# Moving the preparation of the next group of rows to the end of the step in a fused attention and expert kernel

## The diff under test

ScalarE's `next_context` and `next_x` leave the tile loop (p = 1 and p = 2) and stand behind the last `out1`, the rows first. TensorE turns "X" and "C" behind the end of `w_part`, ahead of "G"; the scaling into `xnT` and `cnT` follows the copy of `yT`. VectorE's `split_x` goes to the end of the step, and `positions` behind the first scores of the next step. TensorE makes the first scores ahead of the turn of the normed rows ("H"). `next_moments` keeps its place behind the tile loop and ahead of the last `out2`.

```diff
--- before.py
+++ after.py
@@ -78,16 +78,18 @@
             uses += [f"o2{p - 1}"]
         if attn1:
             uses += [f"T1a{p}", f"T1b{p}"]
-    if prepare:
-        uses += ["X", "C"]
     if attn1 and attn2:
         uses += [f"T2a{TILES - 1}", f"T2b{TILES - 1}"]
     if attn1:
         uses += [f"o1a{TILES - 1}", f"o1b{TILES - 1}"]
     if attn2:
-        uses += [f"o2{TILES - 1}", "P", "G"]
+        uses += [f"o2{TILES - 1}", "P"]
     elif attn1:
         uses += ["B"]
+    if prepare:
+        uses += ["X", "C"]
+    if attn2:
+        uses += ["G"]
     return uses
 
 
@@ -666,6 +668,7 @@
                 normed(group_rows(c_s, g), ch, TILES).then_inc(next_rows, 1)
 
             def next_x(g):
+                act.wait_ge(next_shift_ready, g + 1)
                 normed(group_rows(x_s, g), xh, 0).then_inc(next_rows, 1)
 
             next_context(0)
@@ -756,26 +759,26 @@
                         copy_out("2", turned2(s, p - 1), s, p - 1)
                     if s.attn1 and p:
                         out1(s, p - 1)
-                    if s.prepare and s.attn2 and p == 1:
-                        next_context(s.g + 1)
-                    if s.prepare and s.attn2 and p == 2:
-                        next_x(s.g + 1)
                     if s.attn2:
                         exp2(s, p)
                     if s.attn2 and not s.attn1 and p:
                         copy_out("2", turned2(s, p - 1), s, p - 1)
                     if s.attn1:
                         copy_out("1", pT1, s, p)
-                if s.prepare:
-                    free(s, "X", affine(xnT, take(s, "X"), LN_G, LN_B))
-                    free(s, "C", affine(cnT, take(s, "C"), CLN_G, CLN_B))
                 if s.attn2:
                     copy_out("2", turned2(s, TILES - 1), s, TILES - 1)
                 if s.attn1:
                     out1(s, TILES - 1)
+                if s.prepare and s.attn2:
+                    next_x(s.g + 1)
+                    next_context(s.g + 1)
+                if s.attn1:
                     act.wait_ge(y1_full, s.g + 1)
                     nc.scalar.copy(yT[:].rearrange("p (t b i) -> p b t i", t=TILES, b=PER_TILE),
                                    side_y.rearrange("p b (t i) -> p b t i", t=TILES)).then_inc(y1_read, 1)
+                if s.prepare:
+                    free(s, "X", affine(xnT, take(s, "X"), LN_G, LN_B))
+                    free(s, "C", affine(cnT, take(s, "C"), CLN_G, CLN_B))
                 if s.attn2:
                     free(s, "G", affine(h2T, take(s, "G"), LN2_G, LN2_B))
 
@@ -982,7 +985,7 @@
                         choose(s)
                     dve.wait_ge(rstd_ready, 2 * g + 1)
                     normed(x1, hn, 0).then_inc(hn_ready, 1)
-                    if s.route:
+                    if s.route and not s.attn1:
                         positions(s)
                 else:
                     split_x(s, "X0")
@@ -1000,6 +1003,8 @@
                                             ALU.mult).then_inc(attn2_consts, 1)
                 if s.attn1:
                     scores1_in(s, 0)
+                    if s.route:
+                        positions(s)
                     sums1(s, 0)
                 for p in range(TILES):
                     if s.attn1:
@@ -1014,8 +1019,6 @@
                         out2(s, p - 1)
                     if s.attn2 and not s.attn1 and p > 1:
                         out2(s, p - 2)
-                if s.prepare:
-                    split_x(s, "X")
                 if s.attn1 and s.g + 2 < groups:
                     next_moments(s.g + 2)
                 if s.attn2 and not s.attn1:
@@ -1037,6 +1040,8 @@
                     dve.wait_ge(bank_full[s.bank("B")], s.full("B"))
                     nc.vector.tensor_tensor(bo_s[:], bo_s[:], shared[s.bank("B")][:, 0:P], ALU.add).then_inc(
                         bank_free[s.bank("B")], 1)
+                if s.prepare:
+                    split_x(s, "X")
 
             for s in plan:
                 body(s)
@@ -1266,14 +1271,14 @@
                         done(s, f"Q{h}", mm_x(claim(s, f"Q{h}"), wq1_hi, wq1_lo, h * P))
                 else:
                     ranks(s)
-                if s.attn2:
-                    pe.wait_ge(hn_ready, s.g)
-                    done(s, "H", turn(claim(s, "H"), hn))
                 if s.route:
                     pe.wait_ge(ranks_read, s.g - 1)
                 if s.attn1:
                     wait_read(pe, s, "K")
                     scores1(s, 0)
+                if s.attn2:
+                    pe.wait_ge(hn_ready, s.g)
+                    done(s, "H", turn(claim(s, "H"), hn))
                 if s.attn2:
                     project2(s)
                 if first:
@@ -1301,10 +1306,6 @@
                         values2(s, p - 1)
                     if s.attn1:
                         turn_probs("1", s, p)
-                if s.prepare:
-                    pe.wait_ge(next_rows, 2 * s.g + 4)
-                    done(s, "X", turn(claim(s, "X"), xh))
-                    done(s, "C", turn(claim(s, "C"), ch))
                 if s.attn1 and s.attn2:
                     turn_probs("2", s, TILES - 1)
                 if s.attn1:
@@ -1332,6 +1333,10 @@
                 if first:
                     pe.wait_ge(bv_ready, 1)
                     done(s, "B", mm(claim(s, "B")[:, 0:P], bv_wide[:], wo2_s[:]))
+                if s.prepare:
+                    pe.wait_ge(next_rows, 2 * s.g + 4)
+                    done(s, "X", turn(claim(s, "X"), xh))
+                    done(s, "C", turn(claim(s, "C"), ch))
                 if s.attn2:
                     pe.wait_ge(h2_ready, s.g)
                     done(s, "G", turn(claim(s, "G"), rows_out[:, :, RN:RN + P]))
```

## The computation

```python
def xattn(x, context):                      # first block: 16 heads of 64, one shared key and value head
    xn, cn = layer_norm(x, ln_g, ln_b), layer_norm(context, cln_g, cln_b)
    q = heads(xn @ Wq) * 64 ** -0.5
    k, v = split(cn @ Wkv)
    out = merge(softmax(q @ k.T) @ v) @ Wo
    h, gate = split(xn @ Wff1)
    return out + silu(gate) * h @ Wff2

def ffn(x):                                 # second block: 16 heads of 8, then 8 experts
    hn = layer_norm(x, ln1_g, ln1_b)
    q, k, v = heads(hn @ wq + bq), heads(hn @ wk + bk), heads(hn @ wv + bv)
    x = x + merge(softmax(q @ k.T / sqrt(8)) @ v) @ wo + bo
    hn2 = layer_norm(x, ln2_g, ln2_b)
    e = argmax(hn2 @ gate_w + gate_b)
    return x + relu(hn2 @ w1[e] + b1[e]) @ w2[e] + b2[e]

x = x + xattn(plain_layernorm(x), ctx)
x = x + ffn(plain_layernorm(x))
```

## The kernel as it stood

| what | before |
|---|---|
| median of three runs | 682.9 us |
| profiled execution: time, span | 682.25 us, 680.4 us |
| TensorE matmul (PE) busy | 557.8 us, 82% |
| VectorE (DVE) busy | 434.2 us, 64% |
| ScalarE (ACT) busy | 389.3 us, 57% |
| GpSimd (POOL) busy | 311.2 us, 46% |

### Profiler output for the unedited kernel

The page is one execution under the profiler, slowest core; times in us unless marked ns, Lnnn a source line. Parts: engine busy times, 40 slices in busy tenths (PEclk is TensorE's granted clock), DMA queues, the critical chain, the costliest instruction groups (busy, mean ns, idle before and its releaser), DMA issues. The chain is left out here.

```text
span 680.4 us, 18564 instructions
## 1 busy us (share of the span) xinstructions
PE 557.8 (82%) x7401; PEld 433.3 (64%) x7401; DVE 434.2 (64%) x1104; ACT 389.3 (57%) x656; POOL 311.2 (46%) x312
## 2 busy tenths in 40 slices
PE   0738998998899899989998998899899564099994
PEld 0535765676676667766775676677567353099994
DVE  4056378558855975597389648845884374367773
ACT  2438278537935783688278627944772341178882
POOL 5025065236624652474257317614661531257774
PEclk9859999999999999999999999999999787589998
DMA  8740000000000000000000000130000000533330
GB/s 191 198 172 1 1 2 2 2 1 10 18 10 2 10 24 2 3 17 16 2 3 17 18 1 8 30 138 1 10 20 7 0 32 2 109 88 102 99 98 27
DMA packets 20650, 25.43 MB, mean 37 GB/s; under 512 B 5711, under 2 KB 15956, under 8 KB 20576
## 3 DMA queue, kind: packets, MB, share of 16 engines
q1 hardware_dynamic: 17216, 17.52, 9.5%
q0 software_dynamic: 2784, 6.32, 2.7%
q10 hardware_dynamic: 576, 0.53, 0.4%
HBM read 16.86 MB, written 7.95 MB: 36 GB/s over the span
## 5 line engine op out<-in xcount | busy, mean ns | idle before, releaser
L486 POOL TENSOR_TENSOR rstd_rows<-var_rows,minus_half 128x8 f32<-128x8 f32 (+1 forms) x16 | 21.3, 1332 | 146.8 <-DVE var_rows L837 76.4
L646 ACT COPY pT<-shared 128x512 f32<-128x512 f32 x128 | 67.8, 586 | 0.0
L1108 PE MATMUL score<-oT,wo_s 64*128 64x256 f32 x512 | 59.3, 382 | 3.0 <-ACT oT L652 3.0
L542 POOL TENSOR_TENSOR ffT<-ffT,tanh_g 128x512 f32<-128x512 f32 x32 | 40.7, 1272 | 42.6 <-DVE tanh_g L920 40.6
L1108 PEld LDWEIGHTS score<-oT,wo_s 64*128 64x128 f32 x512 | 50.1, 187 | 9.8 <-issue 3.4
L652 ACT COPY oT<-shared 128x512 f32<-128x512 f32 x64 | 34.3, 588 | 35.1 <-PE shared L1108 34.9
L870 DVE TENSOR_REDUCE max<-score 128x16 f32<-128x1024 f32 x32 | 39.1, 1221 | 22.9 <-PE score L1108 22.9
L1108 PE MATMUL score<-k1T,qT 64*64 64x64 f32 x2048 | 38.6, 224 | 12.2 <-DVE prob_even L876 11.3
L736 ACT COPY qT<-shared 128x512 f32<-128x512 f32 x64 | 37.5, 586 | 17.3 <-PE shared L1108 12.0
L486 POOL TENSOR_TENSOR rstd_next<-var_next,minus_half 128x8 f32<-128x8 f32 x8 | 13.3, 1665 | 73.9 <-DVE var_next L842 73.9
L1108 PEld LDWEIGHTS score<-k1T,qT 64*64 64x64 f32 x2048 | 33.9, 137 | 17.2 <-issue 16.7
(11 more groups left out here) (190 smaller groups left out, 1520.7 us busy)
## 6 DMA issues: line engine op xcount, KB each, us to landing
qT<-sorted_in SPq DMA_DIRECT2D x39, 128.5 KB
expert_all<-in_experts SPq DMA_DIRECT2D x2, 2312.0 KB, 9.7
wo_s<-in_wo SPq DMA_DIRECT2D x2, 512.0 KB, 8.3
sorted_in<-filling SPq DMA_DIRECT2D x5, 128.5 KB, 6.1
out_x<-qT,token_i POOLq DMA_INDIRECT x39
sorted_in<-filling ACTq DMA_DIRECT2D x4, 128.5 KB, 5.5
stage<-in_wq SPq DMA_DIRECT2D x1, 512.0 KB, 3.8
stage<-in_wff SPq DMA_DIRECT2D x1, 512.0 KB, 4.8
```

The source lines that it names most:

```text
L486: nc.gpsimd.tensor_tensor(rstd[which][:, 0:n], var[which][:, 0:n], minus_half[:, 0:n], ALU.pow).then_inc(done, 1)
L542: nc.gpsimd.tensor_tensor(ffT[:, p, :], ffT[:, p, :], tanh_g[:], ALU.mult).then_inc(gated_ready, 1)
L646: free(s, name, nc.scalar.copy(to[:, half * HP // 2:(half + 1) * HP // 2, :], take(s, name)[:].rearrange("p (h t) -> p h t", h=HP // 2)))
L1108: return nc.tensor.matmul(to, lhsT, rhs, start=start, stop=stop)
```

## Forecast, written ahead of the run

TensorE was taken to bound the middle steps; 5 x (5.1 + 2 + 1 + 0.4 - 0.5) = 40 us, plus some 2 and 1 us in steps 0 and 6, gave 726 us, 716 without the clock; forecast 722, within 708 to 736.

## On the chip

Slower: a run takes 6.7% more time than it did.

The kernel after took 728.74 us (median of four runs, 725.44 to 729.32), the kernel before 682.85 us beside it: the ratio is 1.0671 (95% interval 1.0627 to 1.0714), 45.9 us slower. The profiled execution has a span of 726.9 us, for 680.4 us before.

A forecast was written before the change was run, and what follows sets the result against it.

The forecast's parts named there:

- The wait foreseen: Output product in steps 1 to 5: TensorE ready at 327.6, product at about 332.7, a stall of 5.1 us.
- The clock: TensorE behind each stall, steps 1 to 5: a lower granted clock probably takes 2 us more a step.
- the sums with and without the clock: Whole kernel: all terms give 726 us, the same without TensorE's lower clock 716; a value between was taken.
- the row at 0.50: Profile row of the kernel before: in the drain, after an idle stretch, TensorE was granted a clock of 0.50.
- ScalarE's freed time: Tile loop: the two normalisations of 1.65 us each that leave it buy little, 0.5 us a step.
- The ends of the step: Step end: turns and scalings in the open, about 1 us net; later turn of the normed rows adds 0.4.
- Steps 0 and 6: Outside the stalled steps: some 2 us more in step 0 and 1 in step 6.
- The rival that did not come: Middle steps: TensorE's other work covers the stall, freed ScalarE saves about 1 us in six steps: 677 us; faster, chance 0.02.

## Afterwards

### Why the prediction was right in its cause, and where its terms were off

**The main cause.** The change is 45.9 us slower because the moments of the group after next, which VectorE must take after both normalisations of the next group, kept their place ahead of the last division, while the normalisations moved behind ScalarE's last output copy. VectorE takes its instructions in order, so it sat 9.75 us in front of the moments while the division behind them got its input 3.2 us before that wait ended and began only when the moments were done, 5.9 us after its input was there. TensorE's output product waited 4.93 us for that division in each of five steps: 24.7 us. With the 10.8 us that a lower granted clock took behind these waits, that is 35.5 of the 46.5 us between the two profiled executions. Moving the moments alone to the end of the step gave 692.24 us, putting the normalisations alone back gave 693.72 us. Either half of the pair takes away 35 to 36.5 us by the medians, 37 to 38.5 us by the ratios to the kernel before measured beside each; the coupling is the cause, not one place. The Trainium skill, in "TensorE: Matmul & The Clock Gate", section "Architectural detail: the array is 16× 32×32, not 1× 128×128", calls the queues of ScalarE and VectorE strict first in, first out; by that rule a ready division can't pass waiting moments, and the trace agrees: the division stood ready for the last 3.2 us of their wait.

**The wait foreseen, and its size.** The prediction followed the moved normalisations over the moments and the division to the product and put the stall at 5.1 us in steps 1 to 5; it measured 4.93 us in each. The durations were right because all of them, 3.3 us of normalising, 2.6 of moments and 1.3 of dividing, were read from the kernel before and only put in their new order.

**The clock.** The prediction took 2 us a step for a lower granted clock behind the stall, from a stretch at 0.50 behind an idle time in the draining step. It measured 1.46 to 2.96 us, 2.17 in the mean, 10.83 us in all. With ten extra products in the stalled place, whose results nobody reads, the output product still started 4.9 us behind the last useful work, at a clock of 1.00, and the kernel took 717.12 us instead of 728.74: 11.6 us are the clock's. With 19 of them, which ran past the division, it took 732.78 us. The Trainium skill, in "TensorE: Matmul & The Clock Gate", section "Terms", puts the penalty at the throttled time multiplied by one minus the clock's share; in step 4 about 3.2 us were at 0.50 (3.40 us at a mean of 0.53), so an estimate by that rule is 1.6 us, and the trace agrees with 1.46 us. In step 2 the clock had already fallen inside the idle stretch (a mean of 0.76 over the 4.98 us up to the product): that part of the throttled time, some 2.4 us, met no work and cost nothing. Having summed the terms to 726 us, the prediction then gave 722 us, a value between the sums with and without the clock. That step was wrong: the row at 0.50 was the evidence, and 4 of the clock's 10 us were struck off without a row against it; the measured 728.74 us lie above the whole sum.

**ScalarE's freed time.** The prediction credited 0.5 us a step for the 3.3 us of normalising that left the tile loop. That term was wrong: from the first turn of probabilities of tile 0 to that of tile 3, step 4 took 26.09 us before and 26.08 us after. The 3.3 us were on no wait of TensorE's there, and became idle time of ScalarE.

**The ends of the step.** It counted about 1 us net for the turns and scalings laid open at the end, and 0.4 us for the later turn of the normed rows. Put in one by one, the end of the step and its new start cost 0.62 and 0.63 us a step (steps of 64.23 us before, 64.85 with the end alone, 65.48 with both). The first scores reached VectorE 0.5 us earlier (9.25 us behind the copy of `k1T` in step 4, for 9.76 in the same step before the change), but the projections of the second attention then waited 0.87 us for ScalarE's scaling of the turned normed rows (`hnT`), which nothing covered any more.

**The sum.** A stalled step grew by 8.40 us in the mean, for 8.0 summed: the stall came out 0.17 us below its term and the clock 0.17 us above, so that these two misses cancelled, and the 0.5 us of freed time that never came were partly made up by ends 0.15 us cheaper. Steps 0 and 6 grew by 1.29 and 1.17 us, for 2 and 1; the stretch up to step 1, the same program in the kernel after and in the two runs with extra products, took 82.57, 83.39 and 85.06 us, so that the 1.29 us can't be told from this spread. The last 2.06 us, behind step 6, were in no term. Of them 0.56 us lie in step 7 and 1.5 us in the drain ahead of its output product (565.09 us before, 611.62 after), and the expert blocks behind it added nothing. Why the drain took longer is not shown; the granted clock differed there, with 0.74 over the last 6.60 us ahead of that product, for 1.00 over the last 5 us before the change.

**The rival that did not come.** A faster kernel would have asked for the stall to be covered by work that TensorE had anyway. TensorE's order is fixed, and the product stood ahead of the rest of the output sum, 5.45 us of work before the change, that needed nothing from it and could not start.

### What to carry to other kernels

When a producer is moved later, follow every consumer of its semaphore, on all engines: here the costly one was an instruction that the diff did not touch, and what suffered was the next one in the same queue. An idle stretch on TensorE can have a second price behind it, which a row at the lower clock elsewhere in the trace may show beforehand: here it added 44% to the wait (10.83 on 24.7 us). Time freed on an engine that ends no wait buys nothing: 3.3 us a step of ScalarE's did not here.

### What the runs showed of the hardware

The same idle time had different prices: 4.93 us of it in each of steps 2 to 5, which run the same program, were followed by 1.46 to 2.71 us of loss. What differed was how much work the lower clock met. In step 4 the granted clock was 0.98 over the idle stretch and 0.53 over the 3.40 us of work behind it, so the loss is not seen in the window of the wait. In step 2 it was 0.76 over the idle stretch already. In step 1, which lost the most with 2.96 us, it was 0.50 over the first 3.50 us of work and 0.77 over the next 6.00 us. And a float32 product of 128x256 ran as two instructions, 8.47 us for 19 of them or 0.45 us each, twice the 0.23 us that one instruction takes in the trace (3.62 us for 16).
